# A slot-attention and mixture-of-experts kernel: the gelu table, the router and the order of work at the entry to the experts

## The chip, the cores and the metric

One NeuronCore of a Trainium2 chip runs the whole program in one launch. The metric is the time of one execution on the device in microseconds (us). A batch of 32 sequences is worked off in four groups of eight, one after the other, so every stage that is told of here occurs four times.

## What is computed

For each of 32 sequences, `x` (56 slots of 128) takes three rounds of slot attention over a context of 1500 tokens of 128, then goes through a mixture of experts. Only the second half matters for the change:

```python
x = x + slot_attention(layernorm(x), ctx)        # 3 rounds; softmax over the 56 slots; GRU cell
y = layernorm(x)
probs = softmax(y @ router_w.T)                  # 8 experts
vals, idx = top_k(probs, 2)                      # ties: the lower index
for e in range(8):                               # every expert is computed for every row
    w = sum(where(idx == e, vals, 0))
    out += w * (gelu(y @ w1[e].T) @ w2[e].T)     # hidden width 512
x = x + out
```

## The kernel before, in words

The program is written by hand for each engine: every engine has its own queue of instructions, in the order of the code, and waits on semaphores. Nothing is reordered by a planner. Group `i` (0 to 3) is an attention stage of 24 steps and then an expert stage. An array of 448 rows (8 sequences of 56) is kept as four tiles of 112.

**The drain of the attention.** TensorE (PE), VectorE (DVE), ScalarE (ACT) and GpSimd (POOL) finish the last GRU cells: `gate_tanh`, `gate_of_state` and `candidate` on ACT (tanh and identity), `add_slots` and `norm_tile` (L1033) on DVE, the inverse square roots as powers on POOL (`rstd_tile`, L897 and L898). Each normed tile of 112 rows is turned on PE by `turn_ffn_input` (L415); ACT copies the first three tiles together and then the fourth (L826 in float32, L827 in float16); DVE makes the low half of a float16 pair (L1262). The router product is four pairs of float32 passes on PE (L628), one pair a tile.

**The experts.** Expert `e` has four chunks of 128 hidden columns, so there are 32 chunks, n = 0 to 31. `up` is three products (L526), ACT applies gelu in PSUM (L838) and one chunk later writes the high half in float16 (L834, `hid_hi`), DVE writes the low half (L1272, called `hid_lo` here), and `down` is twelve products (L539) three chunks behind `up`. After the four chunks of an expert DVE adds its output, weighted (L1285, four instructions, `mix` here). In step n of DVE stands `hid_lo` of chunk n-1, and then whatever the code hangs on that n. In step n of PE stands `up` of n and then `down` of n-3. `up` of n waits for `hid_lo` of n-4.

**The router.** DVE takes the maximum and subtracts it (L1105, L1106), ACT takes the exponential (L829) and loads the gelu table (L830), DVE sums, inverts and multiplies (L1108 to L1110), and picks the two largest: `largest` is five small instructions, `second_largest` six, `mix_weights` two (L1114 to L1129). They read and write `[112, 4x8]` arrays.

**The next group's context** is prepared during the expert stage, in eight batches b = 0 to 7 through three buffers `ctx_raw`. Batch b takes these steps:
- SP loads it (L308, L309) after `rows_lo` of b-3; between two loads SP issues the DMA transpose of an earlier batch (L314), for which it is held
- ACT squares it (`square_ctx`, L660), DVE sums the squares (`sum_squares`, L991)
- POOL takes the inverse root (L877 an addition, L878 a power) and multiplies the batch by it (`multiply_ctx`, L882, called the multiply)
- ACT casts the high half (`rows_hi`, L665), DVE the low half (`rows_lo`, L995). L882 and L995 both have two operands in SBUF and none in PSUM

Batches 0 and 1 are squared before the experts begin, and the multiply of batch 0 runs at the entry. The code hangs the sum of b on DVE step 4(b-1), `rows_hi` of b on ACT step 4b (2 for b = 0), `rows_lo` of b on DVE step 4b+1 (3 for b = 0), and `mix` of expert e on DVE step 4e+6. From about n = 20 on stand the first queries of the next group (`first_square_h`, `first_queries` L429 and L431).

## Time and profile before

| | us |
|---|---|
| median of 3 runs (760.57 to 763.01) | 761.17 |
| the profiled execution, whole time | 763.91 |
| its span, first to last instruction | 762.1 |
| DVE busy in the span | 643.5 (84%) |
| PE busy in the span | 608.0 (80%) |
| ACT busy, POOL busy | 494.7, 490.0 |

The profile is of one execution. The page gives each engine's busy time, the chain that ended last and the costliest groups of instructions; the trace behind it gives every instruction with its start, its duration and, where its engine had been idle, what released it. Expert stages run from about 186 to 258 us, 362 to 432 us, 538 to 610 us and 714 to 762 us; the last has no next context to prepare.

### The profile page before, as it was taken

The numbers are of one execution on the slowest core, as the hardware profiler recorded it, in microseconds if no ns is written. First come the engines' busy times: TensorE is split into PE (matmuls) and PEld (weight loads), VectorE is DVE, ScalarE is ACT, GpSimd is POOL, SyncE is SP. The second block draws the span as 40 slices with busy tenths as digits, with TensorE's granted clock in tenths as the row PEclk, the third lists the DMA queues.
The fourth block names the chain that finished last, engine by engine and source line by source line (L and its number), as shares of the span: only waits on it lengthen the run. The fifth ranks groups of instructions, "written<-read, shape, count | busy, mean of one in ns | idle before, by whom it ended". The sixth has DMA issues, their size and how long they took to land.

```text
span 762.1 us, 28471 instructions
## 1 busy us (share of the span) xinstructions
PE 608.0 (80%) x12300; PEld 519.2 (68%) x12300; DVE 643.5 (84%) x1382; ACT 494.7 (65%) x972; POOL 490.0 (64%) x426
## 2 busy tenths in 40 slices
PE   2576799987678699996777679997777779998797
PEld 1465689984445589995445579996445579998475
DVE  4767899997996799998997789998897699998665
ACT  3655476764886466765887557676776747775575
POOL 5875388876676188886666278886586258886100
PEclk9755899997998999998899999999798999999799
DMA  9664300000796710000397630000199400000000
GB/s 194 145 176 115 89 4 4 4 4 13 136 225 101 167 45 5 3 4 15 87 222 143 136 85 3 4 4 3 49 223 192 80 19 3 4 3 4 1 1 14
DMA packets 89928, 52.05 MB, mean 68 GB/s; under 512 B 75907, under 2 KB 84755, under 8 KB 89803
## 3 DMA queue, kind: packets, MB, share of 16 engines
q1 hardware_dynamic: 89803, 50.23, 31.0%
q8 instruction: 97, 1.59, 0.9%
q14 instruction: 28, 0.23, 0.1%
HBM read 30.29 MB, written 0.92 MB: 41 GB/s over the span
## 4 chain that ended last, share of the span: by engine, by line
DVE 44%; PE 17%; issue 15%; POOL 11%; ACT 9%; DMA 4%; SPq 1%; DVEq 0%; ACTq 0%
DVE score_ps L1153 8%; DVE soft L1148 5%; DVE top L1142 4%; DVE inv_sum L1200 4%; PE score_ps L539 4%; POOL ctx_raw L882 4%; POOL ctx_rstd L878 3%; DVE ctx_rows L995 3%; DVE ssq L991 2%; DVE hidden L1272 2%; DVE rden L1163 2%; DMA ctx_raw<-in_ctx_dram 2%; PE upd_ps L526 2%; POOL attn L937 2%; POOL soft L953 2%
## 5 line engine op out<-in xcount | busy, mean ns | idle before, releaser
L937 POOL TENSOR_TENSOR attn<-soft,attn 125x672 f16<-125x672 f32 x96 | 140.7, 1467 | 43.8 <-ACT attn L768 43.8
L539 PEld LDWEIGHTS score_ps<-w_t,hidden 128*128 128x128 f16 x1536 | 97.0, 102 | 88.8 <-DVE hidden L1272 79.9
L953 POOL TENSOR_TENSOR soft<-soft,rden 125x672 f32<-125x672 f32 x88 | 115.5, 1312 | 61.2 <-DVE rden L1163 61.2
L539 PE MATMUL score_ps<-w_t,hidden 128*128 128x128 f16 x1536 | 113.9, 228 | 47.1 <-DVE hidden L1272 46.8
L463 PE MATMUL score_ps<-qk,ctx_cols 128*128 128x56 f16 x3456 | 105.5, 187 | 11.2 <-DVE rden L1163 6.8
L463 PEld LDWEIGHTS score_ps<-qk,ctx_cols 128*128 128x128 f16 x3456 | 96.7, 96 | 12.5 <-issue 10.4
L768 ACT CAST attn<-soft 125x672 f16<-125x672 f32 x96 | 71.3, 745 | 44.8 <-POOL soft L953 42.1
L882 POOL TENSOR_TENSOR ctx_raw<-ctx_raw,ctx_rstd 125x1536 f32<-125x1536 f32 x32 | 95.3, 2979 | 3.7 <-DVE normed L1033 1.4
L781 ACT ACTIVATE soft<-soft 125x672 f32<-125x672 f32 x96 | 73.0, 761 | 32.8 <-DVE soft L1148 32.5
L1153 DVE TENSOR_REDUCE score_ps<-soft 125x12 f32<-125x672 f32 x96 | 81.6, 850 | 1.5 <-ACT soft L781 0.9
L477 PE MATMUL upd_ps<-attn,ctx_rows 126*128 126x56 f16 x2304 | 75.9, 188 | 8.2 <-ACT attn L768 4.4
L1148 DVE TENSOR_TENSOR soft<-score_ps,top 125x672 f32<-125x672 f32 x96 | 81.4, 848 | 0.3 <-issue 0.2
L1142 DVE TENSOR_REDUCE top<-score_ps 125x12 f32<-125x672 f32 x96 | 79.1, 824 | 3.0 <-PE score_ps L463 3.0
L477 PEld LDWEIGHTS upd_ps<-attn,ctx_rows 126*128 126x128 f16 x2304 | 73.8, 96 | 9.4 <-ACT attn L768 7.6
L878 POOL TENSOR_TENSOR ctx_rstd<-ctx_ms,mhalf 125x12 f32<-125x12 f32 x32 | 72.7, 2272 | 2.5
L995 DVE TENSOR_TENSOR ctx_rows<-ctx_raw,ctx_rows 125x1536 f16<-125x1536 f32 x32 | 61.1, 1911 | 10.7 <-ACT ctx_rows L665 10.6
L1272 DVE TENSOR_TENSOR hidden<-score_ps,hidden 128x448 f16<-128x448 f32 x64 | 39.7, 621 | 35.2 <-ACT hidden L834 35.0
L991 DVE TENSOR_REDUCE ssq<-ctx_cols 125x12 f32<-125x1536 f32 x32 | 55.7, 1741 | 3.8 <-ACT ctx_cols L660 3.5
L660 ACT ACTIVATE ctx_cols<-ctx_raw 125x1536 f32<-125x1536 f32 x32 | 47.6, 1489 | 16.6 <-DMA ctx_raw<-in_ctx_dram 16.6
L665 ACT CAST ctx_rows<-ctx_raw 125x1536 f16<-125x1536 f32 x32 | 47.3, 1477 | 16.9 <-POOL ctx_raw L882 16.9
L751 ACT ACTIVATE gates<-gru_ps,half_rz 128x112 f32<-128x112 f32 x88 | 26.3, 350 | 44.2 <-PE gru_ps L518 44.2
L877 POOL TENSOR_TENSOR ctx_ms<-ssq,ssq_eps 125x12 f32<-125x12 f32 x32 | 8.1, 254 | 70.1 <-DVE ssq L991 70.0
(157 smaller groups left out, 1389.0 us busy)
## 6 DMA issues: line engine op xcount, KB each, us to landing
ctx_raw<-in_ctx_dram SPq DMA_DIRECT2D x32, 672.0 KB
soft<-in_L_ffn_w_dram SPq DMA_DIRECT2D x16, 256.0 KB, 5.3
ctx_raw<-in_ctx_dram SPq DMA_DIRECT2D x32, 78.0 KB
x_in<-in_x_dram SPq DMA_DIRECT2D x4, 224.0 KB, 2.9
out_dram<-acc SPq DMA_DIRECT2D x4, 224.0 KB, 2.5
ctx_cols<-ctx_rows SPq DMA_TRANSPOSE x24, 7.2
soft<-in_L_xattn_gru_wih_dram SPq DMA_DIRECT2D x1, 192.0 KB, 3.6
soft<-in_L_xattn_gru_whh_dram SPq DMA_DIRECT2D x1, 192.0 KB, 3.9
```

Source lines behind the costliest of these rows:

```text
L463: mm = pe.matmul(score_ps[:, 2 * (s % 2) + c // HALF, o:o + SLOTS], ctx_cols[:, b, cp, c, :], qk[:, g, qp, (b % GROUP) * SLOTS:(b % GROUP ...
L477: pe.matmul(upd_ps[:, gs % 2, o:o + SLOTS], ctx_rows[0:TPE, b, cp, c, :], attn[0:TPE, s % 3, HI, c, :], start=(s % GROUP == 0 and c == 0 a ...
L539: mm = pe.matmul(score_ps[:, 2 + e % 2, t * D:(t + 1) * D], hidden[:, n % HRING, hp, t * ROWS:t * ROWS + D], w2_t[:, wp, e, c * D:(c + 1) ...
L781: nc.scalar.activation(soft[0:TP, n % 4], soft[0:TP, n % 4], ACT.Exp, scale=1.0 / QK_UP)\
L878: chain.link(nc.gpsimd.tensor_tensor(ctx_rstd[0:TP, r], ctx_ms[0:TP, r], mhalf[0:TP, :], ALU.pow))
L882: nc.gpsimd.tensor_tensor(rows, rows, ctx_rstd[0:TP, b % 2].unsqueeze(2).to_broadcast([TP, CHUNKS, D]), ALU.mult).then_inc(ctx_scaled, 1)
L937: nc.gpsimd.tensor_tensor(attn[0:TP, s % 3, LO], soft[0:TP, s % 4], attn[0:TP, s % 3, HI], ALU.subtract).then_inc(attn_ready, 1)
L953: nc.gpsimd.tensor_tensor(a, a, rden[0:TP, s % 2].unsqueeze(2).to_broadcast([TP, CHUNKS, SLOTS]), ALU.mult).then_inc(soft_ready, 1)
L995: nc.vector.tensor_tensor(ctx_rows[0:TP, b, LO], ctx_raw[0:TP, b % RAW], ctx_rows[0:TP, b, HI], ALU.subtract).then_inc(rows_ready, 1)
L1142: nc.vector.tensor_reduce(top[0:TP, n % 2], banks(n), AX_X, ALU.max).then_inc(max_ready, 1)
L1148: nc.vector.tensor_tensor(soft[0:TP, n % 4].rearrange("p (h c) k -> p h c k", h=2), banks(n), tops, ALU.subtract).then_inc(shift_ready, 1)
L1153: nc.vector.tensor_reduce(den_home(s, 0), soft[0:TP, s % 4], AX_X, ALU.add).then_inc(den_ready, 1)
```

## The change

Five things are changed in the code.
- ACT loads the gelu table after the square of batch 1, ahead of the last two GRU cells, and no longer takes the router's exponential.
- POOL takes the exponential as a power of a constant array of e, after the multiply of batch 0 and before the inverse root of batch 1.
- PE turns all four tiles ahead of the router products; the fourth router product stands behind `up` of chunk 0.
- DVE runs the sum, inverse and `largest` at n = 4 (before: at the entry, and n = 1), `second_largest` and `mix_weights` at n = 6 (before: n = 2 and n = 3).
- The statistics of the next `x` go from n = 7 to n = 1; the sums of batches 2 and 3 from n = 4, 8 to 5, 9; `rows_hi` of 1, 2, 3 from 4, 8, 12 to 6, 9, 13; `rows_lo` of 1, 2, 3 from 5, 9, 13 to 7, 10, 14; `mix` of experts 0 and 1 from 6, 10 to 8, 11.

```diff
+        euler = sb("euler", [ROWS, RT, EXPERTS])
+        ROWS_HI_AT = [2, 6, 9, 13, 16, 20, 24, 28]
+        ROWS_LO_AT = [3, 7, 10, 14, 17, 21, 25, 29]
+        SUMS_AT = {2: 5, 3: 9, 4: 12, 5: 16, 6: 20, 7: 24}
+        PICK_AT, MIX_AT = 4, 6
+        MIXED_AT = [8, 11] + [HC * (e + 1) + 2 for e in range(2, EXPERTS)]
...
+            def router_logits(t):
+                return pe.matmul(gru_ps[0:ROWS, 0, t * EXPERTS:(t + 1) * EXPERTS],
+                                 ycols[:, t * ROWS:(t + 1) * ROWS], router_t[:, :], start=True, stop=True)
...
-                turn_ffn_input(i, 1)
-                turn_ffn_input(i, 2)
-                for t in range(RT):
-                    if t == 0:
-                        wait(pe, cols_ready, nth(i, LN_PER, 2))
-                    if t == RT - 1:
-                        turn_ffn_input(i, RT - 1)
-                        wait(pe, cols_ready, nth(i, LN_PER, 3))
-                    mm = pe.matmul(gru_ps[0:ROWS, 0, t * EXPERTS:(t + 1) * EXPERTS],
-                                   ycols[:, t * ROWS:(t + 1) * ROWS], router_t[:, :], start=True, stop=True)
-                mm.then_inc(logits_ready, 1)
+                for t in range(1, RT):
+                    turn_ffn_input(i, t)
+                wait(pe, cols_ready, nth(i, LN_PER, 2))
+                for t in range(RT - 1):
+                    router_logits(t)
...
                     if n < CH:
                         up(i, n)
+                    if n == 0:
+                        router_logits(RT - 1).then_inc(logits_ready, 1)
...
                     square_ctx(i + 1, 1)
+                act.preload_act_table(ACT.Gelu)
                 gate_tanh(i, LAST - 1)
...
-                wait(act, router_shift, nth(i, 1, 1))
-                nc.scalar.activation(rs_e[:], rs_z[:], ACT.Exp).then_inc(router_exp, 1)
-                act.preload_act_table(ACT.Gelu)
...
+            def router_exponentials(i):
+                wait(pool, router_shift, nth(i, 1, 1))
+                nc.gpsimd.tensor_tensor(rs_e[:], euler[:], rs_z[:], ALU.pow).then_inc(router_exp, 1)
...
                     multiply_ctx(0)
+                router_exponentials(i)
...
-                router_probs(i)
+                router_shifts(i)
                 if more:
                     sum_squares(i + 1, 1)
...
-                    if n == 1:
+                    if n == PICK_AT:
+                        router_probs(i)
                         largest(rs_p, ps_1)
-                    if n == 2:
+                    if n == MIX_AT:
                         second_largest()
-                    if n == 3:
                         mix_weights()
...
-                        if n == HC + 3:
+                        if n == 1:
                             wait(dve, x_loaded, nth(i + 1, DMA, DMA))
                             row_stats(x_in)
```

## Rows read from the trace of the kernel before

**Rows 1.** The page: chain that ended last, by engine.
```profile
DVE 44%; PE 17%; issue 15%; POOL 11%; ACT 9%; DMA 4%; SPq 1%; DVEq 0%; ACTq 0%
```
**Rows 2.** Timeline, second entry: start us, us, engine, line, what, [idle, releaser].
```profile
352.71 0.60 ACT L751 ACTIVATE gates<-gru_ps,half_rz 128x112 f32<-128x112 f32 x2 [2.57 <-PE gru_ps L518]
360.23 1.29 PE L628 MATMUL gru_ps<-router_t,ycols 128*112 128x8 f32 x6 [0.53 <-ACT ycols L826]
361.37 0.43 PE L415 MATMUL score_ps<-ident,normed 112*128 112x112 f32 x1
362.14 0.54 PE L628 MATMUL gru_ps<-router_t,ycols 128*112 128x8 f32 x2 [0.34 <-ACT ycols L826]
362.61 2.42 PE L526 MATMUL score_ps<-ycols,w_t 128*128 128x448 f16 x6
363.42 1.28 ACT L830 ACT_TABLE_LOAD   x1
364.72 0.96 ACT L838 ACTIVATE score_ps<-score_ps 128x448 f32<-128x448 f32 x2
```
**Rows 3.** Groups by line and form: POOL's powers.
```profile
L898 POOL TENSOR_TENSOR row_rstd<-row_var,mhalf 112x1 f32<-112x1 f32 x16 | 8.7, 541 | 1.3
L878 POOL TENSOR_TENSOR ctx_rstd<-ctx_ms,mhalf 125x12 f32<-125x12 f32 x32 | 72.7, 2272 | 2.5
```
**Rows 4.** Timeline of DVE, second expert stage.
```profile
366.17 0.62 DVE L1272 TENSOR_TENSOR hidden<-score_ps,hidden 128x448 f16<-128x448 f32 x1 [0.30 <-ACT hidden L834]
370.74 2.23 DVE L995 TENSOR_TENSOR ctx_rows<-ctx_raw,ctx_rows 125x1536 f16<-125x1536 f32 x1
373.42 1.74 DVE L991 TENSOR_REDUCE ssq<-ctx_cols 125x12 f32<-125x1536 f32 x1
375.08 0.61 DVE L1272 TENSOR_TENSOR hidden<-score_ps,hidden 128x448 f16<-128x448 f32 x1
375.61 1.75 DVE L995 TENSOR_TENSOR ctx_rows<-ctx_raw,ctx_rows 125x1536 f16<-125x1536 f32 x1
388.28 0.62 DVE L1272 TENSOR_TENSOR hidden<-upd_ps,hidden 128x448 f16<-128x448 f32 x1 [0.83 <-ACT hidden L834]
397.34 1.73 DVE L991 TENSOR_REDUCE ssq<-ctx_cols 125x12 f32<-125x1536 f32 x1
```
**Rows 5.** Timeline of POOL, the same stage.
```profile
368.60 2.75 POOL L882 TENSOR_TENSOR ctx_raw<-ctx_raw,ctx_rstd 125x1536 f32<-125x1536 f32 x1
375.52 2.27 POOL L878 TENSOR_TENSOR ctx_rstd<-ctx_ms,mhalf 125x12 f32<-125x12 f32 x1
377.88 2.75 POOL L882 TENSOR_TENSOR ctx_raw<-ctx_raw,ctx_rstd 125x1536 f32<-125x1536 f32 x1
```
**Rows 6.** Timeline, setup: L882 begins first and L995 beside it.
```profile
68.44 2.75 POOL L882 TENSOR_TENSOR ctx_raw<-ctx_raw,ctx_rstd 125x1536 f32<-125x1536 f32 x1
68.88 3.92 DVE L995 TENSOR_TENSOR ctx_rows<-ctx_raw,ctx_rows 125x1536 f16<-125x1536 f32 x1 [1.36 <-ACT ctx_rows L665]
```
**Rows 7.** Timeline, first expert stage: L995 begins first and L882 beside it.
```profile
215.90 1.75 DVE L995 TENSOR_TENSOR ctx_rows<-ctx_raw,ctx_rows 125x1536 f16<-125x1536 f32 x1
216.87 3.39 POOL L882 TENSOR_TENSOR ctx_raw<-ctx_raw,ctx_rstd 125x1536 f32<-125x1536 f32 x1
```
**Rows 8.** Timeline, second stage: load of batch 4, and ACT's wait for it.
```profile
379.30 0.58 SPq L308 DMA_DIRECT2D ctx_raw<-in_ctx_dram  x1
385.88 1.48 ACT L660 ACTIVATE ctx_cols<-ctx_raw 125x1536 f32<-125x1536 f32 x1 [1.05 <-DMA ctx_raw<-in_ctx_dram]
```
**Rows 9.** Chain of waits, second stage: batch 3's load, from its second issue.
```profile
373.35 4.96 DMA ctx_raw<-in_ctx_dram
```
**Rows 10.** Timeline of PE, last stage: `down` of chunks 0, 3, 7.
```profile
718.57 0.94 PE L539 MATMUL score_ps<-w_t,hidden 128*128 128x128 f16 x12
723.26 0.83 PE L539 MATMUL score_ps<-w_t,hidden 128*128 128x128 f16 x12
728.21 0.83 PE L539 MATMUL score_ps<-w_t,hidden 128*128 128x128 f16 x12
```

More of the change, by code:

```diff
@@ L1 @@
+import math
 from contextlib import ExitStack
@@ L844, in body @@
                             square_ctx(i + 1, e + 2)
-                        if n == 2:
-                            rows_hi(i + 1, 0)
-                        if e >= 1 and c == 0:
-                            rows_hi(i + 1, e)
+                        if n in ROWS_HI_AT:
+                            rows_hi(i + 1, ROWS_HI_AT.index(n))
                         if n == 4 * HC + 3:
@@ L916, in _ @@
             nc.gpsimd.memset(var_eps[:, :], EPS_LN)
+            nc.gpsimd.memset(euler[:], math.e)
             for e in range(EXPERTS):
@@ L1099, in wide, with router_shifts @@
                 return a.unsqueeze(2).to_broadcast([ROWS, RT, EXPERTS])
-            def router_probs(i):
+            def router_shifts(i):
                 logits = gru_ps[0:ROWS, 0, 0:RT * EXPERTS].rearrange("p (t e) -> p t e", e=EXPERTS)
@@ L1106, in router_probs @@
                 nc.vector.tensor_tensor(rs_z[:], logits, wide(rs_m[:]), ALU.subtract).then_inc(router_shift, 1)
+            def router_probs(i):
                 wait(dve, router_exp, nth(i, 1, 1))
@@ L1205, in divide_update, with mix_expert @@
                     .then_inc(upd_normed, 1)
+            def mix_expert(i, e):
+                wait(dve, down_ready, nth(i, CH, HC * (e + 1)))
+                if e >= 1:
+                    wait(dve, mixed, nth(i, EXPERTS, e))
+                for t in range(RT):
+                    ins = nc.vector.scalar_tensor_tensor(
+                        out=acc[:, t, :], in0=score_ps[0:ROWS, 2 + e % 2, t * D:(t + 1) * D],
+                        scalar=mix[:, t, e:e + 1], in1=acc[:, t, :], op0=ALU.mult, op1=ALU.add)
+                ins.then_inc(mixed, 1)
             def body(i, more):
@@ L1273, in body @@
                                                 hidden[:, k % HRING, HI, 0:PW], ALU.subtract).then_inc(hid_ready, 1)
-                    if n == 1:
+                    if n == PICK_AT:
+                        router_probs(i)
                         largest(rs_p, ps_1)
-                    if n == 2:
+                    if n == MIX_AT:
                         second_largest()
-                    if n == 3:
                         mix_weights()
-                    if e >= 1 and c == 2:
-                        wait(dve, down_ready, nth(i, CH, HC * e))
-                        if e >= 2:
-                            wait(dve, mixed, nth(i, EXPERTS, e - 1))
-                        for t in range(RT):
-                            ins = nc.vector.scalar_tensor_tensor(
-                                out=acc[:, t, :], in0=score_ps[0:ROWS, 2 + (e - 1) % 2, t * D:(t + 1) * D],
-                                scalar=mix[:, t, e - 1:e], in1=acc[:, t, :], op0=ALU.mult, op1=ALU.add)
-                        ins.then_inc(mixed, 1)
-                    if more:
-                        if EARLY <= e + 1 < PAIR and c == 0:
-                            sum_squares(i + 1, e + 1)
-                        if n == 3:
-                            rows_lo(i + 1, 0)
-                        if 1 <= e < PAIR and c == 1:
-                            rows_lo(i + 1, e)
-                        if n == HC + 3:
+                    if n in MIXED_AT:
+                        mix_expert(i, MIXED_AT.index(n))
+                    if more:
+                        for b in SUMS_AT:
+                            if n == SUMS_AT[b]:
+                                sum_squares(i + 1, b)
+                        if n in ROWS_LO_AT:
+                            rows_lo(i + 1, ROWS_LO_AT.index(n))
+                        if n == 1:
                             wait(dve, x_loaded, nth(i + 1, DMA, DMA))
```

## The prediction

> **What bounds the kernel now.** Read the chain of waits first: DVE holds 44% of it [rows 1]. Then go through one expert stage in the timeline, engine by engine; all three stages that prepare a next context repeat the pattern. Times below are of the second group. At the entry PE, ACT and DVE hand single tiles to each other, then the exponential and the table load stand on ACT: the load ends at 364.70 and the first gelu starts at 364.72 [rows 2]. From the first `hid_lo` at 366.17 to 388.28, where DVE waits 0.83, it has no wait that the timeline prints; the sum of batch 5 starts at 397.34 [rows 4]. So after the entry DVE's list of work sets the pace, with the load of a context batch as the next wait: ACT waits 1.05 for batch 4 [rows 8]. From the sum of batch 5 on, the order of both kernels is the same, so its start is my yardstick. The last stage has no next context, and PE sets its pace: `down` of chunks 3 to 7 starts every (728.21 - 723.26) / 4 = 1.24 us [rows 10].
>
> **The table load.** It costs 1.28 us. In the drain ACT idles 2.57 until PE's gates [rows 2], and that gap hides it; without the gap it would cost 1.28 on every entry. The load and the exponential ahead of it leave the first gelu's path.
> The Trainium skill (ScalarE: Activation LUTs, What ACT_TABLE_LOAD costs) puts a switch at 1283 ns and a drain of about 1380 ns. The gelu 0.02 after the load shows no such drain here [rows 2]. By the page the load would overrun the gap by an estimated 0.09 us an entry, 0.4 in all; the sum goes by the rows.
>
> **Turns ahead of products.** The fourth turn is 0.43 and fits roughly into PE's 0.53 wait for the copy; its normed tile comes late in that gap, so the three products start 0 to 0.4 later than 360.23, I take 0.2. They need 1.14 (361.37 - 360.23) [rows 2]. `up` of chunk 0 then starts at 361.6 instead of 362.61: 1.0 earlier. The fourth product (0.54) now lies behind it. `up` is 1.2 (half of 2.42, PE at its low rate) [rows 2], so `up` 1 ends at 364.5, only 0.5 earlier, and ACT does gelu 1 ahead of `hid_hi` 0. `hid_lo` 0 moves from 366.17 to about 365.75. More than half of the entry's gain has gone by there.
>
> **The power.** The trace has no 32-column power. One column costs 541 ns and twelve cost 2272: 157 ns a column, so 541 + 31 x 157 = 5.4 us [rows 3]. Bounds: 2.3 (the longest seen) and 10.8 (if another base and exponent cost twice as much). I take 5.4, on the line of the rows. It starts about 363.95 (`up` 0 ends at 362.8, the fourth product at 363.35, then two small DVE instructions) and ends at 369.35. Its cover is the time until DVE asks at n = 4, about 371.5: 2.1 us to spare. In POOL's queue stand behind it the inverse root and the multiply of batch 1: 2.72 for the root (from a sum's end, 373.42 + 1.74, to 377.88) and 2.75 [rows 4, 5]. That multiply now ends at 374.8, not 371.35, and ACT's `rows_hi` 1, moved to n = 6, waits about 1.5 for it. The load of batch 3 is late there anyway, so this costs nothing.
>
> **DVE's ledger.** `hid_lo` takes 0.53 start to start (375.08 to 375.61), a sum 1.66 (373.42 to 375.08) [rows 4]. From `hid_lo` 0 to `rows_lo` 0 are 4.57 us with three `hid_lo`, so the 13 small top-2 instructions take 2.98, 0.23 each. After: `hid_lo` 0, the statistics of x (nine small instructions, 0.9 to 2.0 at 0.1 to 0.23 each; I take 1.4; before they stood at n = 7), two `hid_lo` and a wait for ACT (0 to 1, I take 0.6), which does `rows_hi` 0 ahead of gelu 3: `rows_lo` 0 starts at 369.3. It took 2.23 because the multiply of batch 1 ran to 371.35; now POOL is in its power and it takes 1.75, ending at 371.0, 2.0 us earlier. The load of batch 3 gains as much. Step 4: `hid_lo`, three instructions (0.68) and `largest` (1.15). Step 5: `hid_lo`, and the sum of batch 2 starts at 373.9.
>
> **The step that decides.** From the start of that sum DVE needs 1.66 + 0.53 + 8 x 0.23 + 0.53 = 4.55 until `rows_lo` 1 (step 7). POOL starts the multiply of batch 2 4.46 after the same start (373.42 to 377.88) [rows 4, 5]. Before, `rows_lo` 1 stood beside POOL's small power, which doesn't disturb it: 375.61 with 1.75, beside 375.52 [rows 4, 5]. Beside a multiply it is shut out: begun 0.44 after one it took 3.92, until 71.19 plus 1.6 [rows 6]; and a multiply begun after `rows_lo` ends 2.6 after it, 3.39 in all [rows 7]. The top-2 work moved to n = 6 puts `rows_lo` 1 at 378.45, 0.09 behind the multiply's 378.36. It then ends at 381.1 + 1.6 = 382.7, not 380.2. If the power is longer, the multiply stays ahead, as both then wait for POOL's multiply of batch 1, DVE by way of ACT.
> The Trainium skill says the same of such a pair (SBUF — State Buffer, Who interferes with whom): whichever starts first keeps the shared ports for its whole instruction. The rule counts the small powers too, and there the row differs: it decides, and I use the rule for the multiplies alone. Without such a lock the sum would be the first rival's, about 761.
> Queued behind the stalled `rows_lo` 1 are all `hid_lo` and so `down`, and SP's load of batch 4, issued at 382.75 instead of 379.30. It took 6.58 to ACT's square [rows 8]; and batch 3's took 0.4 + 4.96 [rows 9]. I take both as ends. ACT's square comes at 388.1 to 389.3 instead of 385.88, and what hangs on it, `hid_lo` 11 (388.28 before) and the sum of batch 5, 1.9 to 3.1 later. The stage's early gain is already in these times.
>
> **The sum.** Three stages at 1.9 to 3.1, less in the first group, where the old order lost time itself at [rows 7]: I take 2.2, so +6.6. The last stage: `up` 1 starts 0.5 earlier. Three steps from `down` 0 took 4.69 instead of 3.72 because of the top-2 work, 1.0 lost [rows 10]. Now 1.8 is put in twice, of which DVE's spare 0.7 a step (1.24 - 0.53) hides one part and its lead over `down` another (0 to a step of 1.24; half is 0.6): 0.5 lost each time, 1.0 again. So -0.5. In all 6.1: 763.91 becomes 770.0 for an execution like the profiled one, which is 2.74 above the median. On the median of 761.17: 767.3, the forecast.
>
> **The rivals.**
> - *`rows_lo` 1 isn't shut out.* The 0.09 is small; a single delay on POOL turns it. Then the multiply waits 1.7, which only `rows_hi` 2 sees. `rows_lo` 1 ends at 380.2, the load of batch 4 starts 0.9 later than before and comes -0.3 to +0.9: three stages at about +0.2 and the last at -0.5: 761.3. For it: DVE was first in [rows 7], and the order before kept the two apart.
> - *The entry's gain is kept.* The power and the top-2 work are hidden, and each group keeps the 1.0 of its first `up`: 761.17 - 4.0 = 757.2. For it: batch 3's load is 2.0 earlier, DVE idles at 388.28. Against it: DVE's list before batch 5's sum is as long as before.
> - *The other side: the power costs 10.8 us.* It decides from about 7.5 us, where DVE at n = 4 (371.5) starts to wait. At 10.8 DVE loses 3.3 more in each of four stages: 767.3 + 13.2 = 780.5. Slower.
> - *The table isn't kept.* If the loaded set lacks tanh, loads are put in before the tanhs and before the gelus. Two fit 2.57 just; the third fills the new gap before gelu 0. 761 to 766, as 0 to 1.28 shows four times.
>
> **How the numbers follow.** Chances: collision 0.40 (763.6 to 770.5), `rows_lo` not shut out 0.23 (759 to 764), gain kept 0.25 (755.5 to 759), long power 0.07, table 0.05. About 0.3%, 2.3 us, is what a measurement of this kernel tells from no change, so the bounds are 758.9 and 763.5. Faster: 0.23 of the kept gain and 0.03 of the second case, 0.26. Slower: 0.40 + 0.07 + 0.02 + 0.02 = 0.51. Same: 0.23. The range goes from 756.5 to 770.5 and leaves out the long power and the edges. The forecast's own range is 763.6 to 770.5.
>
> **What would show it.** Right: no table load between the last copy and the first gelu; `up` 0 about 1 us earlier against the drain; a POOL power of 5.4 us; `rows_lo` 1 with 3.5 to 4.4 us instead of 1.75 in three stages, and its load later by 3. Wrong: `rows_lo` 1 at 1.75 beside a multiply of 3.4 to 4.4; a second table load; DVE waiting at L1108; the sum of batch 5 less than 37.1 us after the first router product (360.23 to 397.34).

## The result, and the profile after

The changed kernel takes 772.06 us (median of 4 runs, 770.80 to 772.60) against 761.36 for the kernel before on the same chip (4 runs, 760.57 to 763.01). The ratio is 1.0131, 95% interval 1.0099 to 1.0163: slower by 1.3%, clear of 1. The medians are 10.7 us apart, where 6.1 was forecast, and 772.06 lies above the range, which ended at 770.5. The profiled executions differ by less, 771.73 against 763.91 (spans 769.6 and 762.1), because the one of before was 2.55 above its median and the one of after 0.33 below its own. The traces therefore explain 7.5 us of span.

The page after: busy time of each engine, and the chain that ended last [rows 1].

```profile
PE 612.7 (80%) x12300; PEld 527.5 (69%) x12300; DVE 652.8 (85%) x1382; ACT 494.3 (64%) x968; POOL 518.4 (67%) x431
...
DVE 43%; PE 17%; issue 15%; POOL 14%; ACT 7%; DMA 2%; SPq 1%; DVEq 0%; ACTq 0%
```

DVE has the same 1382 instructions as before and is 9.3 us longer busy with them: some of them became longer. POOL's share of the chain rose from 11% to 14%, ACT's fell from 9% to 7%.

ACT in the timeline, second group, after (start, us, engine, line, what, [idle before, releaser]). L672 is `rows_hi`, here of batches 1 and 4. The load and the first gelu answer to [rows 2], the square of batch 4 at 390.16 to [rows 8].

```profile
351.55 1.28 ACT L824 ACT_TABLE_LOAD   x1
...
364.31 0.53 ACT L843 ACTIVATE score_ps<-score_ps 128x448 f32<-128x448 f32 x1 [1.75 <-PE score_ps L537]
...
377.31 1.47 ACT L672 CAST ctx_rows<-ctx_raw 125x1536 f16<-125x1536 f32 x1 [3.25 <-POOL ctx_raw L885]
...
390.16 1.48 ACT L667 ACTIVATE ctx_cols<-ctx_raw 125x1536 f32<-125x1536 f32 x1 [1.95 <-DMA ctx_raw<-in_ctx_dram]
...
401.85 1.47 ACT L672 CAST ctx_rows<-ctx_raw 125x1536 f16<-125x1536 f32 x1 [2.83 <-POOL ctx_raw L885]
```

The load is hidden in the drain, and the first gelu follows `up` 0. Below it ACT now waits for POOL's multiplies (`rows_hi` 1 and 4). DVE after, which answers to [rows 4]: `hid_lo` 0, `rows_lo` 0, the sum of batch 2, the `hid_lo` ahead of `rows_lo` 1 with a wait for ACT, `rows_lo` 1, `rows_lo` 3, the normalization of the next x, the sum of batch 5.

```profile
366.65 0.62 DVE L1293 TENSOR_TENSOR hidden<-score_ps,hidden 128x448 f16<-128x448 f32 x1
...
370.57 1.75 DVE L1004 TENSOR_TENSOR ctx_rows<-ctx_raw,ctx_rows 125x1536 f16<-125x1536 f32 x1
...
375.20 1.74 DVE L1000 TENSOR_REDUCE ssq<-ctx_cols 125x12 f32<-125x1536 f32 x1
...
379.78 0.62 DVE L1293 TENSOR_TENSOR hidden<-upd_ps,hidden 128x448 f16<-128x448 f32 x1 [0.61 <-ACT hidden L839]
380.32 3.91 DVE L1004 TENSOR_TENSOR ctx_rows<-ctx_raw,ctx_rows 125x1536 f16<-125x1536 f32 x1
...
397.46 1.75 DVE L1004 TENSOR_TENSOR ctx_rows<-ctx_raw,ctx_rows 125x1536 f16<-125x1536 f32 x1
...
399.66 3.01 DVE L1024 TENSOR_SCALAR normed<-x_in,mv,row_rstd 112x128 f32<-112x128 f32 x4
...
403.13 1.74 DVE L1000 TENSOR_REDUCE ssq<-ctx_cols 125x12 f32<-125x1536 f32 x1
```

POOL after, which answers to [rows 3, 5]: the router power, root and multiply of batch 1, the multiplies of batches 2 and 4.

```profile
365.00 5.44 POOL L906 TENSOR_TENSOR rs_e<-euler,rs_z 112x32 f32<-112x32 f32 x1 [0.56 <-DVE rs_z L1115]
...
370.70 3.75 POOL L881 TENSOR_TENSOR ctx_rstd<-ctx_ms,mhalf 125x12 f32<-125x12 f32 x1
374.53 2.75 POOL L885 TENSOR_TENSOR ctx_raw<-ctx_raw,ctx_rstd 125x1536 f32<-125x1536 f32 x1
...
379.87 2.75 POOL L885 TENSOR_TENSOR ctx_raw<-ctx_raw,ctx_rstd 125x1536 f32<-125x1536 f32 x1
...
397.56 4.25 POOL L885 TENSOR_TENSOR ctx_raw<-ctx_raw,ctx_rstd 125x1536 f32<-125x1536 f32 x1
```

The forecast collision is there: `rows_lo` 1 begins 0.45 behind the multiply of batch 2 and takes 3.91 instead of 1.75 (3.92 in the two other groups). Two other collisions were not forecast. The root of batch 1 begins 0.13 behind `rows_lo` 0 and takes 3.75 instead of 2.29, so a power is held too when DVE was first. And `rows_lo` 3 and the multiply of batch 4 begin within 0.1: the multiply takes 4.25 instead of 2.75, and the normalization of x, behind `rows_lo` 3, takes 3.01, where it took 1.65 before:

```profile
395.23 1.65 DVE L1015 TENSOR_SCALAR normed<-x_in,mv,row_rstd 112x128 f32<-112x128 f32 x4
```

This pair did not end the same way in every group. In the first it is as here (multiply 4.52, normalization 3.01), though the multiply's record begins 0.16 ahead of that of `rows_lo` 3. In the third `rows_lo` 3 begins 0.41 behind the multiply and is itself held (3.96), and the normalization takes its plain 1.10.

To see where the time went I cut each stage at three points: E, the start of the multiply of batch 0 at the entry (360.07 before, 361.69 after in the second group); S, the start of the sum of batch 5 (397.34, 403.13); M, the last `mix`.

| us | before | after | difference |
|---|---|---|---|
| start to the first E | 183.53 | 183.87 | +0.3 |
| E to S, three stages | 38.03, 37.27, 37.25 | 41.47, 41.44, 41.69 | +12.0 |
| S to M, three stages | 36.77, 35.13, 36.75 | 33.69, 33.52, 35.39 | -6.0 |
| M to the next E (the third to ACT's copy, at the same place), three attentions | 101.74, 103.43, 101.34 | 102.66, 104.22, 101.49 | +1.9 |
| last stage, from ACT's copy to the end of the last `mix` | 47.86 | 47.15 | -0.7 |

The loss arises in E to S. Half of it comes back from S to M, and the clock rows further down show what goes with that. The +1.9 of the three attentions stays open. The moved load is no sufficient cause: run 7 below has it at the same place, and the three stretches take 101.86, 103.22 and 101.37 there. In each of the fifteen profiles of this study the three values of E to S lie within 0.9 us of each other (in seven of them within 0.3), so the experiments are read by this stretch and by the ratio.

SP's queue before (the issue of a transposing DMA, L314), and after (the same issue and the load of batch 4).

```profile
373.80 5.46 SPq L314 DMA_TRANSPOSE ctx_cols<-ctx_rows  x1
```

```profile
373.15 5.42 SPq L321 DMA_TRANSPOSE ctx_cols<-ctx_rows  x1
384.26 0.33 SPq L315 DMA_DIRECT2D ctx_raw<-in_ctx_dram  x1
```

Before, the load of batch 4 at 379.30 [rows 8] came right behind that issue (373.80 + 5.46 = 379.26), though `rows_lo` 1 had been over at 377.36. After, the queue was free at 378.57 and the load waited for `rows_lo` 1 (380.32 + 3.91 = 384.23).

### The profile page after: what moved, and what is told of

It reads as the page before. It is cut to its first block, busy times and chain, and to the rows that moved or that the text cites. A ratio compares the mean times of both kernels' runs of the same rounds, so it can differ in the third digit from the quotient of the medians.

```text
span 769.6 us, 28464 instructions
## 1 busy us (share of the span) xinstructions
PE 612.7 (80%) x12300; PEld 527.5 (69%) x12300; DVE 652.8 (85%) x1382; ACT 494.3 (64%) x968; POOL 518.4 (67%) x431
## 4 chain that ended last, share of the span: by engine, by line
DVE 43%; PE 17%; issue 15%; POOL 14%; ACT 7%; DMA 2%; SPq 1%; DVEq 0%; ACTq 0%
DVE score_ps L1164 8%; DVE soft L1159 5%; DVE top L1153 4%; POOL ctx_raw L885 4%; DVE inv_sum L1211 4%; POOL ctx_rstd L881 4%; PE score_ps L550 4%; DVE ctx_rows L1004 4%; DVE rden L1174 2%; DVE ssq L1000 2%; POOL rs_e L906 2%; DVE hidden L1293 2%; PE upd_ps L537 2%; DVE acc L1223 2%; DVE npre L1190 2%
## 5 line engine op out<-in xcount | busy, mean ns | idle before, releaser
L550 PEld LDWEIGHTS score_ps<-w_t,hidden 128*128 128x128 f16 x1536 | 104.0, 106 | 92.3 <-DVE hidden L1293 78.7
L550 PE MATMUL score_ps<-w_t,hidden 128*128 128x128 f16 x1536 | 119.8, 235 | 52.9 <-DVE hidden L1293 52.4
L470 PE MATMUL score_ps<-qk,ctx_cols 128*128 128x56 f16 x3456 | 107.4, 188 | 11.2 <-DVE rden L1174 6.8
L470 PEld LDWEIGHTS score_ps<-qk,ctx_cols 128*128 128x128 f16 x3456 | 98.7, 97 | 12.4 <-issue 10.9
L885 POOL TENSOR_TENSOR ctx_raw<-ctx_raw,ctx_rstd 125x1536 f32<-125x1536 f32 x32 | 93.5, 2921 | 3.7 <-DVE normed L1042 1.4
L788 ACT ACTIVATE soft<-soft 125x672 f32<-125x672 f32 x96 | 73.1, 761 | 33.2 <-DVE soft L1159 32.7
L881 POOL TENSOR_TENSOR ctx_rstd<-ctx_ms,mhalf 125x12 f32<-125x12 f32 x32 | 77.0, 2406 | 2.5
L1004 DVE TENSOR_TENSOR ctx_rows<-ctx_raw,ctx_rows 125x1536 f16<-125x1536 f32 x32 | 68.6, 2144 | 9.7 <-ACT ctx_rows L672 9.7
L672 ACT CAST ctx_rows<-ctx_raw 125x1536 f16<-125x1536 f32 x32 | 47.2, 1476 | 22.7 <-POOL ctx_raw L885 22.5
L537 PE MATMUL upd_ps<-ycols,w_t 128*128 128x448 f16 x192 | 55.3, 408 | 0.0
L1293 DVE TENSOR_TENSOR hidden<-upd_ps,hidden 128x448 f16<-128x448 f32 x64 | 39.1, 618 | 18.3 <-ACT hidden L839 18.3
```

Source lines behind the costliest of these rows:

```text
L470: mm = pe.matmul(score_ps[:, 2 * (s % 2) + c // HALF, o:o + SLOTS], ctx_cols[:, b, cp, c, :], qk[:, g, qp, (b % GROUP) * SLOTS:(b % GROUP ...
L550: mm = pe.matmul(score_ps[:, 2 + e % 2, t * D:(t + 1) * D], hidden[:, n % HRING, hp, t * ROWS:t * ROWS + D], w2_t[:, wp, e, c * D:(c + 1) ...
L881: chain.link(nc.gpsimd.tensor_tensor(ctx_rstd[0:TP, r], ctx_ms[0:TP, r], mhalf[0:TP, :], ALU.pow))
L885: nc.gpsimd.tensor_tensor(rows, rows, ctx_rstd[0:TP, b % 2].unsqueeze(2).to_broadcast([TP, CHUNKS, D]), ALU.mult).then_inc(ctx_scaled, 1)
L1004: nc.vector.tensor_tensor(ctx_rows[0:TP, b, LO], ctx_raw[0:TP, b % RAW], ctx_rows[0:TP, b, HI], ALU.subtract).then_inc(rows_ready, 1)
L1293: nc.vector.tensor_tensor(hidden[:, k % HRING, LO, 0:PW], up_home(k), hidden[:, k % HRING, HI, 0:PW], ALU.subtract).then_inc(hid_ready, 1)
```

## The experiments

All ratios are to the kernel before, run beside on the same chip. The changed kernel has 1.0131 and E to S of 41.5, 41.4, 41.7; the kernel before 38.0, 37.3, 37.3.

**1. The first collision taken away.** `rows_lo` 1 goes to step 6.

```diff
-        ROWS_LO_AT = [3, 7, 10, 14, 17, 21, 25, 29]
+        ROWS_LO_AT = [3, 6, 10, 14, 17, 21, 25, 29]
```

> The changed kernel with rows_lo of batch 1 at step 6 instead of 7, right behind the top-2 work. It should start near 379.2, ahead of the multiply of batch 2 (379.87), and take 1.75 instead of 3.91. Theory A (this collision carries most of the loss): the load of batch 4 is issued about 2.5 us earlier than 384.26, each of three stages gains 1.5 to 2.2, the whole 4 to 6: near 766.5 to 768. Theory B (the first rows_lo, which starts before the root of batch 1 and holds it up, and the second collision at rows_lo 3 carry it): under 1.5 in all, 770.5 to 772. In both the multiply of batch 2 takes 3.4 to 4 instead of 2.75.

1.0067 (1.0038 to 1.0095); E to S 39.58, 39.54, 39.46. DVE and POOL in its timeline, second group:

```profile
380.33 1.76 DVE L1004 TENSOR_TENSOR ctx_rows<-ctx_raw,ctx_rows 125x1536 f16<-125x1536 f32 x1
...
396.43 3.92 DVE L1004 TENSOR_TENSOR ctx_rows<-ctx_raw,ctx_rows 125x1536 f16<-125x1536 f32 x1
...
381.00 3.70 POOL L885 TENSOR_TENSOR ctx_raw<-ctx_raw,ctx_rstd 125x1536 f32<-125x1536 f32 x1
...
395.98 2.75 POOL L885 TENSOR_TENSOR ctx_raw<-ctx_raw,ctx_rstd 125x1536 f32<-125x1536 f32 x1
```

`rows_lo` 1 is first now and takes 1.76; the multiply is held instead (3.70), which costs less. Theory A holds: E to S is 1.9 to 2.2 shorter a stage, and the ratio falls by 0.0064, which is 4.9 us. But `rows_lo` 3 now stands 0.45 behind the multiply of batch 4 and is held in every group (3.91, 3.92, 3.82).

**2. Both collisions taken away.**

```diff
-        ROWS_HI_AT = [2, 6, 9, 13, 16, 20, 24, 28]
-        ROWS_LO_AT = [3, 7, 10, 14, 17, 21, 25, 29]
+        ROWS_HI_AT = [2, 6, 9, 12, 16, 20, 24, 28]
+        ROWS_LO_AT = [3, 6, 10, 13, 17, 21, 25, 29]
```

> As the run before, and with rows_hi and rows_lo of batch 3 one step earlier (12 and 13), so that rows_lo 3 no longer starts beside the multiply of batch 4 (both within 0.1 to 0.4 us now), and the normalization of x behind it doesn't either. If both collisions are separate costs: another 1 to 2 us a stage, 762 to 766 in all. If the second one only uses slack that the tail has anyway (the stretch from the sum of batch 5 on got 1.3 to 3.1 shorter by itself): no more than 1 us below the run before. Above the run before: the order before it needed rows_lo 3 late.

1.0022 (0.9997 to 1.0048); E to S 38.28, 38.27, 38.26, another 1.2 to 1.3. The second collision is a cost of its own. Moving `rows_lo` 1 and the two casts of batch 3 by one step each takes back 8 of the 10 us that the ratio of 1.0131 stands for.

**3. The second collision alone taken away.** The second line of the diff with 7 left in place of 6.

> The changed kernel with rows_hi and rows_lo of batch 3 one step earlier (12 and 13), rows_lo 1 left at step 7. The first collision stays (rows_lo 1 3.9 us). If the second collision is a cost of its own, as it was with rows_lo 1 moved (1.0067 to 1.0022): ratio 1.008 to 1.010 instead of 1.013. If it only matters once the first is gone: 1.012 to 1.014.

1.0102 (1.0069 to 1.0136). This interval overlaps that of the changed kernel; the stretch decides: E to S 40.42, 40.41, 40.42, shorter by 1.0 to 1.3, as much as in the step from run 1 to run 2. The two costs add.

**4. The power made short.**

```diff
-                nc.gpsimd.tensor_tensor(rs_e[:], euler[:], rs_z[:], ALU.pow).then_inc(router_exp, 1)
+                nc.gpsimd.tensor_tensor(rs_e[:], euler[:], rs_z[:], ALU.subtract).then_inc(router_exp, 1)
```

The exponential is left out, so the router's output is no longer right.

> The changed kernel with a subtraction of the same size in place of the router power (the router's weights are then wrong; nothing else is left out). GpSimd's 5.44 us shrink to a few tenths, so the root and the multiply of batch 1 come up to 5 us earlier. Theory A (order on DVE against the multiplies): rows_lo 1 is now clear of the multiply of batch 2 only if that one moves; the multiply of batch 1 then falls on rows_lo 0 as in the kernel before (2.23 instead of 1.75). I expect 2 to 5 us less, 767 to 770. Theory C (the length of the power is what costs, by way of the late multiply of batch 1 and the late rows_hi 1): 8 or more less, 762 to 764.

Both theories missed, with the sign: 1.0166 (1.0125 to 1.0206), slower than with the power; E to S 42.55, 42.54, 42.79. DVE, then POOL, second group:

```profile
373.63 3.11 DVE L1004 TENSOR_TENSOR ctx_rows<-ctx_raw,ctx_rows 125x1536 f16<-125x1536 f32 x1
384.10 4.28 DVE L1004 TENSOR_TENSOR ctx_rows<-ctx_raw,ctx_rows 125x1536 f16<-125x1536 f32 x1
...
368.06 0.25 POOL L906 TENSOR_TENSOR rs_e<-euler,rs_z 112x32 f32<-112x32 f32 x1 [0.58 <-DVE rs_z L1115]
...
372.37 2.75 POOL L885 TENSOR_TENSOR ctx_raw<-ctx_raw,ctx_rstd 125x1536 f32<-125x1536 f32 x1
...
384.01 2.75 POOL L885 TENSOR_TENSOR ctx_raw<-ctx_raw,ctx_rstd 125x1536 f32<-125x1536 f32 x1
```

Without 5.2 us of power the multiply of batch 1 lands at 372.37, ahead of `rows_lo` 0, which is then shut out (3.11), and `rows_lo` 1 falls 0.09 behind the next multiply (4.28). The long power had kept that pair apart. So its length was not what made the change slow. What it would cost where the shorter one meets no collision, this run does not show.

**5. The turns ahead, alone, in the kernel before.**

```diff
-                turn_ffn_input(i, 1)
-                turn_ffn_input(i, 2)
...
+                for t in range(1, RT):
+                    turn_ffn_input(i, t)
+                wait(pe, cols_ready, nth(i, LN_PER, 2))
+                for t in range(RT - 1):
+                    router_logits(t)
...
+                    if n == 0:
+                        router_logits(RT - 1).then_inc(logits_ready, 1)
```

> The kernel before with one part of the change: turns ahead of the router products, and the fourth product behind up of chunk 0. The exponential stays on ACT and the table load behind it, so the fourth product's later end (0.5 to 1.2 later) delays the exponential, the load and gelu 0. Expected: gelu 0 up to 1 us later in four stages, 0 to 4 us slower, 761 to 765. If hid_lo's pace swallows it: 761.

1.0014 (0.9988 to 1.0040): no difference that this measurement tells; E to S 38.31, 37.43, 37.62, longer by 0.2 to 0.4.

**6. The changed entry with the order of before.** Sums, `rows_hi`, `rows_lo`, `mix`, statistics and top-2 work at their old steps; the power stays.

```diff
...
-        PICK_AT, MIX_AT = 4, 6
+        PICK_AT, MIX_AT = 1, 2
...
```

> The changed entry alone: power on GpSimd, table load in the drain, turns ahead, but rows_hi, rows_lo, the sums, the top-2 work, the mixes and the statistics of x at the places of the kernel before (top-2 at steps 1 to 3). DVE then stands at the sum of the exponentials until the power ends, 8.75 us after the entry's multiply, where it came there 6.7 after it before. Theory A (late top-2 work is needed only as cover of the power; the order before has no collision): from the entry's multiply to the sum of batch 5 about 39.5 us (37.3 before, 41.5 changed), ratio to the kernel before 1.003 to 1.009. If the wait for the power costs its full 3 us in four stages and the multiply of batch 1 then falls on rows_lo 0: 1.012 to 1.018.

1.0142 (1.0103 to 1.0180), which is the second case. DVE waits for the power at the sum of the exponentials:

```profile
370.54 0.20 DVE L1119 TENSOR_REDUCE gru_ps<-rs_e 112x4 f32<-112x32 f32 x1 [3.21 <-POOL rs_e L906]
```

E to S is 40.55, 39.81, 40.25 (2.5 to 3.0 longer than before), and the last stage 51.22 instead of 47.86. Here the length of the power does cost. So the late top-2 work has a purpose; most of the loss came from where `rows_lo` 1 and 3 came to stand with it (runs 1 and 2).

**7. The power twice.**

```diff
+                nc.gpsimd.tensor_tensor(rs_q[:], euler[:], rs_z[:], ALU.pow)
                 nc.gpsimd.tensor_tensor(rs_e[:], euler[:], rs_z[:], ALU.pow).then_inc(router_exp, 1)
```

> The changed kernel with the router power done twice on GpSimd, 10.9 us in a row. It measures the cover of the power and what the rival of a long power would have cost. DVE asks for the exponentials at step 4, about 9.8 us after the entry's multiply; they would be there at 14.2: a wait of 4.4 in each of four stages, and the multiply of batch 1 comes 5.4 later. Prediction's rival: 3.3 a stage, 13 in all. I expect 10 to 20 us above the changed kernel, ratio 1.027 to 1.040. If the later multiplies get clear of rows_lo 1 and give something back: 1.020 to 1.027.

1.0329 (1.0300 to 1.0357). DVE's wait at step 4:

```profile
379.81 0.20 DVE L1120 TENSOR_REDUCE gru_ps<-rs_e 112x4 f32<-112x32 f32 x1 [2.96 <-POOL rs_e L907]
```

Two powers of 5.45 and 5.43 cost 3.8 to 4.3 in each of three stages and 6.4 in the last (53.51 against 47.15). The rival of a power of 10.8 us, priced at 3.3 in each of four stages, was too cheap by 0.5 to 1 in three and by 3 in the last. Why the last pays more was not tried; it has no next context to prepare.

**8. Both collisions gone, and `rows_lo` 0 ahead of the root of batch 1.** Run 2 with 1 for 2 in `ROWS_HI_AT` and 2 for 3 in `ROWS_LO_AT`.

> The kernel with both collisions removed (rows_lo 1 at step 6, batch 3 at 12 and 13), and rows_hi and rows_lo of batch 0 one step earlier (1 and 2), so that rows_lo 0 is over before the root power of batch 1 begins. The root should take 2.29 instead of 3.75 and the multiply of batch 1 come 1.4 earlier; ACT's rows_hi 1 waits less by as much. If that held-up root is what keeps the stage 1.0 us above the kernel before (38.27 against 37.27 from the entry's multiply to the sum of batch 5): ratio 0.998 to 1.000. If the rest is DVE's list, or rows_hi 0 in front of the third gelu costs as much: 1.002 to 1.004, as before the move.

0.9982 (0.9955 to 1.0009); E to S 37.66, 37.63, 37.63. The second group in POOL's timeline and in DVE's:

```profile
364.10 5.45 POOL L906 TENSOR_TENSOR rs_e<-euler,rs_z 112x32 f32<-112x32 f32 x1 [0.57 <-DVE rs_z L1115]
...
370.44 2.27 POOL L881 TENSOR_TENSOR ctx_rstd<-ctx_ms,mhalf 125x12 f32<-125x12 f32 x1
...
368.55 1.75 DVE L1004 TENSOR_TENSOR ctx_rows<-ctx_raw,ctx_rows 125x1536 f16<-125x1536 f32 x1
```

The root is back at 2.27. And `rows_lo` 0 begins 4.45 us into the 5.45 us power, 1.00 before its end, and neither gets longer. In [rows 4, 5] a `rows_lo` ran wholly inside a power of 2.27 with its plain 1.75. In these rows a power that is under way does not hold `rows_lo`.

The 12.0 us of E to S are now accounted for, over three stages: 6.0 with the first collision (run 1), 3.8 with the second (run 2), 1.9 with the held root and the step moved for it (this run); 0.4 is left.

**9. The picks taken from the shifted logits.** On top of run 8. Only the new first pick is shown; the second pick reads the shifted logits too, and the probabilities stand at step 6.

```diff
...
+                chain.link(nc.vector.scalar_tensor_tensor(out=ps_k, in0=rs_z[:], scalar=0.0, in1=rank[:],
+                                                          op0=ALU.is_equal, op1=ALU.mult))
+                chain.link(nc.vector.tensor_reduce(rs_m[:], ps_k, AX_X, ALU.max))
+                chain.link(nc.vector.tensor_tensor(ps_1, ps_k, wide(rs_m[:]), ALU.is_equal))
...
```

> The kernel with both collisions gone and rows_lo 0 at step 2, and the two picks taken from the shifted logits instead of the probabilities (the largest is where the shifted logit is zero), so that they wait for no exponential: first pick (3 small DVE instructions) at the entry, second pick at step 4, the probabilities and the weights at step 6. Two small instructions fewer, and 3 of them in DVE's wait at the entry. Theory D (with the collisions gone, DVE's list and SP's queue share the pace: each load of a batch stands behind a transposing issue of 5.3 to 6.7 us): rows_lo 1 about 1 us earlier, the load of batch 4 as well, from the entry's multiply to the sum of batch 5 36.6 to 37.0 instead of 37.63; ratio 0.993 to 0.997. If the multiplies set the pace: 0.998.

0.9964 (0.9943 to 0.9985): a kernel with the power on POOL that is faster than before, by 0.4%. Not by E to S, which in sum is only 0.3 us shorter than in the kernel before; the last stage, 46.46 instead of 47.86, is half of the 2.7 us. E to S is 37.45, 37.42, 37.43, only 0.2 shorter than run 8 and not the 0.6 to 1.0 that theory D gave; `rows_lo` 1 did come 0.9 earlier, but by `rows_lo` 3 (31.76 after E against 31.97) most of it was gone.

**10. The exponential by tanh on ACT, order of before.** No power; turns ahead and the load in the drain are kept.

```diff
...
+                    if n == 0:
+                        wait(act, router_shift, nth(i, 1, 1))
+                        nc.scalar.activation(rs_e[:], rs_z[:], ACT.Tanh, scale=0.5).then_inc(router_exp, 1)
...
+                chain.link(nc.vector.tensor_scalar(rs_q[:], rs_e[:], -1.0, 1.0, ALU.mult, ALU.add))
+                chain.link(nc.vector.reciprocal(rs_q[:], rs_q[:]))
+                chain.link(nc.vector.scalar_tensor_tensor(out=rs_e[:], in0=rs_e[:], scalar=1.0, in1=rs_q[:],
+                                                          op0=ALU.add, op1=ALU.mult))
...
```

(The run before, in this text, is run 6.)

> As the run before, but the exponential is computed on ACT as (1 + t) / (1 - t) with t = tanh(z / 2), behind the first gelu and from the same loaded table, with three more small DVE instructions (0.7 us); no power on GpSimd. Table load in the drain and turns ahead as in the change, order of the kernel before. Nothing waits at step 1. First gelu 2.0 us, hid_lo 0 about 1.1 earlier after the entry's multiply than before; DVE's list is 0.7 longer. Theory A: the entry's gain is kept in part, 36.3 to 37.3 from the entry's multiply to the sum of batch 5, ratio 0.995 to 0.999. If the loads of batches 3 and 4 set the pace, not DVE's list: 1.000. If the longer list opens a new collision of rows_lo and a multiply: 1.003 or more.

0.9993 (0.9965 to 1.0021); E to S 38.02, 37.25, 37.52: nothing gained. `rows_lo` 0 starts 11.05 after E, 0.4 later than before (10.67). `hid_lo` 0 comes 1.1 earlier after E, but six instructions more, 1.5 us, stand between it and `rows_lo` 0: the three new ones, and the sum, inverse and multiplication that DVE had run ahead of `hid_lo` 0 before. So DVE's list took more than the entry gave.

**11. Tanh with the picks from the logits, and what it ran into.** Three runs with the same work. (The run before, for the picks, is run 9.)

> The tanh version in the order of the kernel before, with the picks from the shifted logits as in the run before: first pick at the entry, second at step 1, the rest at steps 2 and 3. rows_lo 0 should start about 0.6 to 0.9 earlier than in the tanh version (11.05 after the entry's multiply), and the load of batch 3, its transposing issue and the load of batch 4 with it. Theory D: 36.5 to 37.0 from the entry's multiply to the sum of batch 5 (37.25 to 38.0 in the tanh version), ratio 0.994 to 0.998. If rows_lo 0 falls on the multiply of batch 1 (7.64 to 10.39) and is shut out: no gain, 0.999.

1.0049 (1.0025 to 1.0073), E to S 39.43, 38.84, 38.97: a miss. DVE and POOL, second group:

```profile
367.78 2.48 DVE L1121 TENSOR_SCALAR rs_p<-rs_e 112x32 f32<-112x32 f32 x1
...
367.47 2.75 POOL L888 TENSOR_TENSOR ctx_raw<-ctx_raw,ctx_rstd 125x1536 f32<-125x1536 f32 x1
```

An instruction of 0.17 us takes 2.48, from 0.31 behind the multiply to its end. Then its form was changed:

```diff
-                chain.link(nc.vector.tensor_scalar(rs_p[:], rs_e[:], -1.0, 1.0, ALU.mult, ALU.add))
+                chain.link(nc.vector.scalar_tensor_tensor(out=rs_p[:], in0=rs_e[:], scalar=-1.0, in1=euler[:],
+                                                          op0=ALU.mult, op1=ALU.add))
```

> The run before it with tanh and picks from the logits came out slower than expected (1.0049), and its trace shows one small DVE instruction, a TENSOR_SCALAR of 112x32 from rs_e to rs_p, with 2.48 us instead of 0.17, from 367.78 to the end of GpSimd's multiply of batch 1 (367.47 to 370.22). Here it is replaced, in the same place, by a SCALAR_TENSOR_TENSOR of the same size that computes the same thing with a tile of ones. Theory E (a multiply on GpSimd shuts out DVE by the form of its instruction, not by its size; the three-operand form passes, as the neighbouring SCALAR_TENSOR_TENSOR and TENSOR_TENSOR instructions do): the instruction takes 0.19, rows_lo 0 starts 2.3 earlier unless it then falls on the same multiply (it would come at 10.4 after the entry's multiply, which ends at 10.39), from the entry's multiply to the sum of batch 5 36.5 to 37.2 instead of 38.84, ratio 0.995 to 0.999. Rival (any DVE instruction that reads and writes SBUF alone is shut out): 2.5 us again, or the wait moves to the reciprocal behind it; ratio 1.005 as before.

1.0042 (1.0015 to 1.0068), E to S 39.21, 38.57, 39.17; theory E fell:

```profile
366.77 2.49 DVE L1121 SCALAR_TENSOR_TENSOR rs_p<-rs_e,euler 112x32 f32<-112x32 f32 x1
```

The tile of ones had given it a second operand in SBUF. The last run has the first form again, and only two steps of the list are swapped, so that the probabilities come ahead of the multiply:

```diff
                     if n == PICK_AT:
-                        second_largest()
+                        router_probs(i)
                     if n == MIX_AT:
-                        router_probs(i)
+                        second_largest()
```

> The tanh version with picks from the logits, and only the order of two steps swapped: the probabilities (with the instruction that took 2.48) at step 1, the second pick at step 2. The same instructions, but the held one now starts about 6.0 after the entry's multiply, 1.6 ahead of the multiply of batch 1, and should take 0.17 again. Theory F (an instruction of any size with SBUF operands alone, started under a multiply, is held to its end, and this one instruction was the whole loss of that version): rows_lo 0 at 10.3 instead of 12.7 after the entry's multiply, from there to the sum of batch 5 36.5 to 37.3 instead of 38.8 to 39.4, ratio 0.994 to 0.999 instead of 1.0049. Rival (the early picks themselves cost it, by the later hid_lo 0): ratio 1.002 or more.

0.9956 (0.9939 to 0.9974), the lowest ratio of all, though its interval overlaps those of runs 8 to 10; E to S 37.20, 36.74, 36.39, and `rows_lo` 0 starts 10.42 after E instead of 12.73.

```profile
363.19 0.17 DVE L1121 TENSOR_SCALAR rs_p<-rs_e 112x32 f32<-112x32 f32 x1
...
364.78 2.75 POOL L888 TENSOR_TENSOR ctx_raw<-ctx_raw,ctx_rstd 125x1536 f32<-125x1536 f32 x1
```

Same instructions, other order: 0.9% apart. `rows_lo` 0 gains 2.31, which is what the held instruction had lost (2.48 - 0.17), and E to S 2.1 to 2.6. So theory F's cause is shown. Its rule was too wide: in the kernel before, the statistics of x, which read and write SBUF, begin under the multiply of 377.88 to 380.63 [rows 5] and take the same 0.86 as after the change (at 367.19), where no multiply runs.

```profile
379.37 0.86 DVE L1005 BATCH_NORM_STATS2 stats<-x_in 112x6 f32<-112x128 f32 x4
```

The Trainium skill (SBUF — State Buffer, Who interferes with whom) fits all of these rows but the powers. By it DVE contends when it has two SBUF inputs, or in the two-port modes that `tensor_scalar` can enter, and not with a single input outside those modes. The held instructions here are `rows_lo` and the three-operand form (two SBUF inputs), the small `tensor_scalar` and the normalization. For the powers, see the last section.

## Why the prediction was right or wrong

- **The table load**: right. 1.28 in the drain, none at the entry; ACT still waits 1.27 for PE's gates behind it. The rival that the table isn't kept is out.
- **Turns ahead**: right for `up` 0, too small behind it. `up` 0 starts at 362.99, 1.30 after E, instead of 2.54: 1.2 earlier (forecast 1.0). `hid_lo` 0 is 4.96 after E instead of 6.10, 1.1 earlier, where I had kept 0.4. I had put the fourth product at 0.54 between `up` 0 and `up` 1; from its start to that of `up` 1 PE took 0.26 (364.06 to 364.32).
- **The power**: right. 5.44 for 5.4; it ends 2.4 before DVE asks at 372.85 (forecast 2.1).
- **`rows_lo` 0**: forecast 9.2 after E (369.3), measured 8.88.
- **"Before, `rows_lo` 1 stood beside POOL's small power, which doesn't disturb it"**: true of that row and drawn too wide. I took from it that powers stay out of collisions. The root of batch 1 began behind `rows_lo` 0 and was held (3.75), the multiply ended 15.6 after E and not 14.7, and `rows_hi` 1 waited 3.25 and not 1.5. "So this costs nothing" missed too: run 8 removes it, together with a shift of one step, for 0.6 a stage.
- **The step that decides**: right in its outcome, with some luck. The forecast had `rows_lo` 1 0.09 behind the multiply, less than its own sum is good for. It was 0.45, as DVE waited 0.61 for ACT at the `hid_lo` ahead of it (379.78), a wait that the sum did not have. `rows_lo` 1 ends 22.5 to 22.6 after E in all three groups (forecast 22.6). In the second the load of batch 4 is issued 22.57 after E, 3.3 later than before (forecast 3.4), and ACT's square comes 28.47 after E, 2.7 later, inside the 28.0 to 29.2 forecast. Run 1 shows that it is a cause and not a companion: without it 1.9 to 2.2 a stage are gone, about the 2.2 that the sum had.
- **The term that failed: "the sum of batch 5, 1.9 to 3.1 later", taken as 2.2 a stage.** It came 3.4, 4.2 and 4.4 later, 4.0 in the mean. The first collision had been priced, and two others had no term: the held root, 0.6 a stage, and a second pair. The list between step 10 and step 16 was not gone through: the change puts `rows_lo` 3 at step 14, beside the multiply of batch 4, and the normalization behind it. Runs 2 and 3 give that second collision 1.0 to 1.3 a stage. In the first two stages it shows in the normalization (3.01 against 1.45 and 1.65), in the third in `rows_lo` 3 itself (3.96).
- **"From the sum of batch 5 on, the order of both kernels is the same, so its start is my yardstick"**: wrong. The order is the same, the time isn't: 6.0 us come back there. Windows of 9 us from S, before and then after: both windows of the first group, then the second window of the second group. The columns are the window, its length, the busy us (and instructions) of PE, PE's weight loads, DVE, ACT and POOL, then PE's clock, the DMA share and GB/s (PE's clock is the granted one, a mean over the window between its two levels of 1.2 GHz, 0.5, and 2.4 GHz, 1.0):

```profile
221.56:230.56 9.00, 5.47 (x61) 3.71 (x61) 8.23 (x12) 7.41 (x13) 5.84 (x5) 1.00 1.00 189
230.56:239.56 9.00, 8.76 (x62) 7.16 (x63) 4.57 (x8) 3.99 (x9) 6.94 (x3) 0.62 0.91 146
...
406.34:415.34 9.00, 8.76 (x79) 6.75 (x79) 4.63 (x9) 5.56 (x12) 6.90 (x3) 0.81 0.81 163
```

```profile
225.34:234.34 9.00, 7.84 (x61) 6.03 (x61) 7.83 (x12) 7.42 (x13) 5.23 (x3) 0.66 1.08 192
234.34:243.34 9.00, 8.47 (x93) 6.67 (x94) 6.68 (x11) 7.22 (x14) 6.25 (x4) 1.00 0.79 161
...
412.13:421.13 9.00, 8.47 (x93) 6.67 (x94) 6.69 (x11) 7.22 (x14) 6.25 (x4) 1.00 0.95 153
```

  In the first group before, the clock is low in the second window, where PE is busy for 8.76 of the 9.00 us; after, it is low in the first, and at 1.00 in the second. In the 45 stages of the fifteen profiles, S to M goes with the clock of that second window: 36.4 to 37.1 us at 0.62 to 0.64 (12 stages), 34.3 to 35.7 at 0.81 (25), 33.2 to 33.7 at 1.00 (8). No run set the clock, so the tie is shown, and that the clock is the cause is not.
- **The last stage**: -0.7, forecast -0.5, near it by two misses that cancel. From ACT's copy `down` 0 comes 1.05 earlier and not 0.5, and to `down` 7 it is 0.34 slower than before and not equal.
- **The sum**: three stages at +12.0 and not +6.6, with -6.0 and +1.9 that had no term. The sign and the first cause were right, the size was not, and the two misses of opposite sign hid each other in part: without the 6.0 from S to M the forecast would have been further off.
- **The rivals.** `rows_lo` 1 not shut out: out, it was held in all three groups. The entry's gain kept: out in this order; run 10 shows one way in which it is lost (DVE's list takes the gain), and the last run comes out 0.4% faster than before. The long power: out at 5.44, and run 7 gives its price.

## What to carry to other kernels

Before moving an instruction on one of two engines that can hold each other up, write both lists with times side by side over the whole stretch that moves, and look at each pair that lands within a microsecond: one step in a list decided 5 us here, and the place of a 0.17 us instruction 7. A long instruction is not a cost by its length alone: find out what it keeps apart, and what it covers. Put the work that takes two SBUF operands either clearly ahead of the other engine's long instruction or clearly behind it; where they must meet, let the one wait whose delay costs less: in run 1 the held multiply took 0.95 longer and cost less than the held `rows_lo` of 3.91.

## What the runs showed of the hardware that was not expected

- A DVE instruction of 112x32 takes 2.48 or 2.49 us instead of 0.17 or 0.19 when it starts under POOL's multiply and is of the forms of run 11. The cost is what is left of the multiply, whatever the size of the instruction held.
- Where the two begin within 0.2 us of each other, the times of the records do not tell which is held: `rows_lo` 0.09 behind the multiply was held (4.28, run 4), and 0.16 behind it was not, while the multiply took 4.52 (first group of the changed kernel).
- POOL's power of 12 columns took 3.75 instead of 2.29 when `rows_lo` had begun 0.13 earlier, which is the rest of `rows_lo` (370.57 + 1.6 - 370.70) and then 2.27. The other way round `rows_lo` was not held: it took 1.75 from 0.09 behind a power [rows 4, 5] and from 4.45 into one of 5.45 (run 8). The Trainium skill (SBUF — State Buffer, Who interferes with whom) lets whoever issues first have the shared ports for its whole instruction. That holds here where a multiply or `rows_lo` is clearly first, and not where a power is first; there the measurement decides. Why was not tried.
- The power costs 5.43 to 5.45 us for 112x32, on the line of 541 and 2272 for 1 and 12 columns [rows 3].
- The issue of one transposing DMA with a batch's load behind it held SP's queue for 4.6 to 7.1 us, and the load was issued only then. In the kernel before, `rows_lo` 1 ended 1.9 before the queue was free (377.36, 379.26), so by these rows it could have ended that much later at no cost to the load of batch 4.
